# The next image's normalisation inside the attention and projection steps

### What does this kernel compute?

```
m = mean(x, channels); s = var(x, channels)
xn  = (x - m) / sqrt(s + 1e-6)
qkv = conv1x1(xn, w_qkv)
agg = conv1x1(conv5x5(qkv, w_dw, per channel), w_pw, per group)
q, k, v of [qkv, agg]:  q, k = relu(q), relu(k)
a   = (v k^T) q / (sum of (k) q + 1e-15)            # per group of 8 channels
x   = x + batchnorm(conv1x1(a, w_proj))
t   = tokens(x);  h = (t - mean(t)) / sqrt(var(t) + 1e-5)
e   = argmax(softmax(h gate_w + gate_b))             # one expert of 8, by rank within its capacity
x   = image(t + prob * (relu(h w1[e] + b1[e]) w2[e] + b2[e]))
```

### What does the change do?

The first image is normalised before the loop, and its first qkv product is run there (`lead_in`). In the steps of each image but the last, step `s` also does the mean, the square, the variance, the inverse root and the multiplication for a tile of the next image, and the last two steps and the end run the eight windows of the next image's first qkv product. The last image has a list of its own without these. The variance of a tile is taken in four products of 32 output columns each, over 128 points each; its root and reciprocal are taken per tile over 128 x 128 elements, and four products broadcast it. The squares lie in the buffers `toep` that GpSimd fills for the convolution, so GpSimd waits for the last inverse of an image before it starts on its matrices. One of the two `xt` buffers now holds the next image's tile and the other the tile that is added to the projection. The variance uses a bank of the ring `T`.

```diff
 def layer_norm(ph):
-    for u in range(NT + 1):
+    for u in range(NT + 2):
+        if u >= 2:
+            ph["inverse"](u - 2)
         if u < NT:
             ph["mu"](u)
-        if u == 5:
-            ph["recip"](0)
-        if u:
+            ph["square"](u)
+        if 1 <= u <= NT:
             ph["var"](u - 1)
-        if u == 4:
-            ph["root"](0)
-        if u in (6, 7):
-            for v in range(2):
-                ph["norm"](2 * (u - 6) + v)
-    ph["root"](1)
-    ph["recip"](1)
-    for u in range(4, NT):
-        ph["norm"](u)
+        if u >= 2:
+            ph["norm"](u - 2)
+
+def lead_in(ph):
+    layer_norm(ph)
+    for w in range(NT):
+        ph["window"](0, w)
 
-def image(ph):
-    ph["ln"]()
-    ph["qkv"](0)
+def image(ph, more):
     ph["tr"](0)
...
     for s in range(NT + 3):
         if s % 2 == 0 and s + 2 < NT:
             ph["den"](s // 2 + 1)
-        if s >= 3:
-            ph["count"](s - 3)
         if s < NT:
             ph["attend"](s)
+        if more and 1 <= s <= NT:
+            ph["inverse"](s - 1)
+        if more and s < NT:
+            ph["mu"](s)
         if s % 2 == 0 and s + 2 < NT:
             ph["recip"](s // 2 + 1)
+        if more and 1 <= s <= NT:
+            ph["norm"](s - 1)
+        if more and s == 0:
+            ph["square"](s)
         if 1 <= s <= NT:
             ph["proj"](s - 1)
+        if more and s < NT:
+            ph["var"](s)
+        if more and s > NT:
+            for w in ((0, 1), (2, 3, 4, 5))[s - NT - 1]:
+                ph["window"](0, w)
         if 2 <= s < NT + 2:
             ph["moments"](s - 2)
             ph["logit"](s - 2)
         if s >= 3:
+            ph["count"](s - 3)
             ph["rank"](s - 3)
+    if more:
+        for w in (6, 7):
+            ph["window"](0, w)
...
-        std = [kt[0:8, i * 256:(i + 1) * 256] for i in range(2)]
+        std = [kt[:, 4096 + i * 128:4224 + i * 128] for i in range(2)]
...
-        sq = [cif[:, 8 * YW + i * 1024:8 * YW + 1024 + i * 1024].rearrange("p (k n) -> p k n", k=KC) for i in range(2)]
+        sq = [toep[:, i, :, :, :].rearrange("p g q m -> p (g q m)").rearrange("p (k n) -> p k n", k=KC) for i in range(2)]
...
             with pool.Fori(0, B) as b:
+                hold(pool, inv_done, b * NT + NT)
                 for t_ in range(NCHUNK):
...
                 def var(u):
-                    for h in range(2):
-                        at = 7 - (2 * (u % 4) + h)
-                        for k in range(KC):
-                            last = mm(Sb[u // 4][0:8, 0:256], c_["row7"][:, at:at + 8], sq[u % 2][:, k, 256 * h:256 * h + 256],
-                                      start=u % 4 + h + k == 0, stop=u % 4 + h + k == 5)
-                    last.then_inc(ss_done, 1)
+                    pe.wait_ge(sq_done, count_of(b, u) + 1)
+                    o, done = tbank(b, ("var", u))
+                    for k in range(KC):
+                        for j in range(4):
+                            last = mm(o[32 * j:32 * j + 32, 0:128], mean_w[:, 0:32], sq[u % 2][:, k, 128 * j:128 * j + 128],
+                                      start=k == 0, stop=k == 1)
+                    last.then_inc(done, 1)
 
                 def norm(u):
-                    if u % 4 == 0:
-                        pe.wait_ge(inv_done, b * 2 + u // 4 + 1)
+                    pe.wait_ge(inv_done, count_of(b, u) + 1)
                     o, done = bank(b, ("norm", u))
-                    for h in range(2):
-                        r = 2 * (u % 4) + h
-                        last = mm(o[:, 256 * h:256 * h + 256], ident[0:8, r:r + 1].to_broadcast([8, 128]), std[u // 4],
+                    for j in range(4):
+                        last = mm(o[:, 128 * j:128 * j + 128], ident[:, 32 * j:32 * j + 1].to_broadcast([128, 128]), std[u % 2],
                                   start=True, stop=True)
                     last.then_inc(done, 1)
...
                         mm(o[:, 128:YW], xb[:, 1, rows], gated_id, start=False, stop=True).then_inc(done, 1)
+                        if more and j == 0:
+                            ln["norm"](s)
...
                     for j in range(4):
                         o, done = tfull(act, b, ("proj", s, j))
                         A(y1[s % 2][:, j, :], o[:, 0:YW], ACT.Copy).then_inc(done, 1)
+                        if more and s + 1 < NT and j == 0:
+                            ln["square"](s + 1)
                         if s and j == 1:
                             root2(s - 1)
...
+            lead_in(norms(None))
+            with dve.Fori(0, B - 1) as b:
+                one_image(b, True)
+            one_image(B - 1, False)
```

More of the change, by code:

```diff
@@ L40 @@
 _at = 0
-for _name, _n in (("ident", 128), ("gmask", 128), ("gm16", 16), ("carry0", NE), ("rev", NE), ("row7", 15),
+for _name, _n in (("ident", 128), ("gmask", 128), ("gm16", 16), ("carry0", NE), ("rev", NE),
                   ("slot_id", 4), ("block_at", NE * NSB), ("upto", NE * NE), ("step", NIT)):
@@ L48, with __init__, __call__, arrived @@
 class Ring:
[L51 to L57, removed]
+    def __init__(self, size, lead, body, last):
+        assert len(lead) % size == 0 and len(body) % size == 0
+        self.size, self.per, base = size, len(body) // size, len(lead) // size
+        place = lambda keys, first: {k: (n % size, first + n // size) for n, k in enumerate(keys)}
+        self.lead, self.body, self.last = place(lead, 0), place(body, base), place(last, base + (B - 1) * self.per)
+    def __call__(self, b, key):
+        if b is None:
+            return self.lead[key]
+        if isinstance(b, int) and b == B - 1:
+            return self.last[key]
+        bank, n = self.body[key]
+        return bank, b * self.per + n
+    def arrived(self, b, key):
+        bank, n = self.body[key]
+        assert n - self.per == self.lead[key][1] and bank == self.lead[key][0]
+        return bank, b * self.per + (n - self.per)
 def nothing(*_):
@@ L155, in psum_rings, with banks @@
-    return Ring(3, main), Ring(2, turn)
+    def banks(more):
+        main, turn = [], []
+        ph = dict(inverse=nothing, square=nothing, recip=nothing, prep=nothing, out=nothing, vka=nothing, den=nothing,
+                  moments=nothing, logit=nothing, count=nothing, rank=nothing,
+                  mu=lambda u: main.append(("mu", u)), norm=lambda u: main.append(("norm", u)),
+                  var=lambda u: turn.append(("var", u)),
+                  window=lambda t, w: main.append(("qkv", t, w)),
+                  qkv=lambda t: main.extend(("qkv", t, w) for w in range(NT)),
+                  tr=lambda t: turn.extend(("tr", t, m) for m in range(NTR)),
+                  conv=lambda t, half: turn.extend(("ct", t, p - 1) for p in range(4 * half, 4 * half + 4)
+                                                   if p and CHUNKS[t][0] != "q"),
+                  flush=lambda t: turn.append(("ct", t, 7)),
+                  attend=lambda s: main.extend(("inv", s, c) for c in range(4)),
+                  fold=lambda step: turn.extend(("fold", c) for c in range(4 * step)),
+                  proj=lambda s: turn.extend(("proj", s, j) for j in range(4)))
+        if more is None:
+            lead_in(ph)
+        else:
+            image(ph, more)
+        return main, turn
@@ L158, in mixer_and_dispatch @@
+    lead, body, last = banks(None), banks(True), banks(False)
+    return Ring(3, lead[0], body[0], last[0]), Ring(2, lead[1], body[1], last[1])
 def mixer_and_dispatch(nc, keep, D):
@@ L297, in mixer_and_dispatch, with x_arrived, count_of, grid_ready @@
         chain = sem("chain")
-        XT = Ring(2, [("ln", u) for u in range(NT)] + [("proj", u) for u in range(NT)])
+        def x_arrived(b, u):
+            return (xt_in[u % 2], u // 2 * 16 + 16) if b is None else (xt_in[0], b * 128 + (4 + u) * 16 + 16)
+        def count_of(b, u):
+            return u if b is None else (b + 1) * NT + u
         def full(eng, b, key):
-            bank, n = G[key]
-            eng.wait_ge(g_full[bank], b * G.per + n + 1)
+            bank, n = G(b, key)
+            eng.wait_ge(g_full[bank], n + 1)
             return Gb[bank], g_out[bank]
         def tfull(eng, b, key):
-            bank, n = T[key]
-            eng.wait_ge(t_full[bank], b * T.per + n + 1)
+            bank, n = T(b, key)
+            eng.wait_ge(t_full[bank], n + 1)
             return Tb[bank], t_out[bank]
         def emptied(eng, b, key):
-            bank, n = G[key]
-            hold(eng, g_out[bank], b * G.per + n + 2)
+            bank, n = G(b, key)
+            hold(eng, g_out[bank], n + 2)
         def temptied(eng, b, key):
[L318 to L323, removed]
+            bank, n = T(b, key)
+            hold(eng, t_out[bank], n + 2)
+        def grid_ready(eng, b, t_, windows=(NT - 3, NT - 2, NT - 1)):
+            for w in windows:
+                bank, n = G(b, ("qkv", t_, w)) if t_ else G.arrived(b, ("qkv", 0, w))
```

(204 more changed lines are left out.)

26 lines of the change are left out of this document (9 added, 17 removed).

### Where does the old version spend its time?

The page is one execution under the profiler, slowest core; times in us unless marked ns, Lnnn a source line. Parts: engine busy times, 40 slices in busy tenths (PEclk is TensorE's granted clock), DMA queues, the critical chain, the costliest instruction groups (busy, mean ns, idle before and its releaser), DMA issues. The chain is left out here.

```text
span 6369.4 us, 97685 instructions
## 1 busy us (share of the span) xinstructions
PE 5591.1 (88%) x32740; PEld 4540.3 (71%) x32740; DVE 3473.2 (55%) x5639; ACT 2838.7 (45%) x4594; POOL 2321.5 (36%) x1883
## 2 busy tenths in 40 slices
PE   7978898898898889889888988987999999999975
PEld 4756677576577657657666775766888888888864
DVE  4545555554555555555555555544666666666652
ACT  2433343343344333333333333434676767676742
POOL 1322232232234123223322322323465656555550
PEclk9989999999999899989999999998999999999986
DMA  5853223314323322332332233133444444544329
GB/s 164 243 178 108 97 89 122 118 67 129 109 94 125 105 100 94 119 109 100 123 100 97 89 115 111 67 129 110 146 146 160 149 160 151 163 145 150 113 83 400
DMA packets 481573, 824.32 MB, mean 129 GB/s; under 512 B 53182, under 2 KB 341895, under 8 KB 479105
## 3 DMA queue, kind: packets, MB, share of 16 engines
q1 hardware_dynamic: 424064, 698.99, 33.6%
q0 software_dynamic: 39680, 86.67, 4.1%
q10 hardware_dynamic: 17408, 33.56, 1.4%
HBM read 510.93 MB, written 331.11 MB: 132 GB/s over the span
## 5 line engine op out<-in xcount | busy, mean ns | idle before, releaser
L495 POOL TENSOR_TENSOR toep<-dwt,pwt 128x512 f32<-128x512 f32 x512 | 671.7, 1319 | 1434.7 <-PE V L638 1422.3
L1308 PE MATMUL H<-rowt,w 128*128 128x512 f32 x3408 | 840.3, 404 | 56.2 <-ACT hid L1377 48.1
L1320 PE MATMUL Y<-w,hid 128*128 128x256 f32 x6816 | 820.0, 280 | 0.0
L1308 PEld LDWEIGHTS H<-rowt,w 128*128 128x128 f32 x3408 | 647.5, 193 | 226.4 <-ACT hid L1377 66.5
L1320 PEld LDWEIGHTS Y<-w,hid 128*128 128x128 f32 x6816 | 807.5, 188 | 0.1
L638 PE MATMUL V<-conv_hi_a,toep_hi_a 128*128 128x256 f32 x2048 | 626.1, 306 | 104.8 <-issue 79.8
L594 PE MATMUL G<-xn,wq 128*128 128x512 f32 x1536 | 688.1, 607 | 22.8 <-ACT xn L818 11.5
L638 PE MATMUL V<-conv_in,toep_hi_a 128*128 128x256 f32 x2048 | 600.4, 293 | 0.0
L594 PEld LDWEIGHTS G<-xn,wq 128*128 128x128 f32 x1536 | 295.8, 195 | 385.5 <-issue 373.2
L638 PEld LDWEIGHTS V<-conv_hi_a,toep_hi_a 128*128 128x128 f32 x2048 | 400.2, 195 | 137.7 <-issue 110.6
L1440 DVE TENSOR_TENSOR hid<-act_out,hid 128x512 fp32r<-128x512 f32 x568 | 371.5, 691 | 135.1 <-ACT hid L1377 134.7
(11 more groups left out here) (208 smaller groups left out, 11643.8 us busy)
## 6 DMA issues: line engine op xcount, KB each, us to landing
spill<-grid SPq DMA_DIRECT2D x192, 578.0 KB, 2.8
conv_in<-spill SPq DMA_DIRECT2D x384, 289.0 KB, 4.7
w1s<-in_w SPq DMA_DIRECT2D x71, 1024.0 KB
w2s<-in_w SPq DMA_DIRECT2D x71, 1024.0 KB, 5.8
xt<-in_x SPq DMA_DIRECT2D x128, 512.0 KB, 4.8
slots<-q SPq DMA_DIRECT2D x81, 536.0 KB, 9.9
rows<-slots SPq DMA_DIRECT2D x71, 536.0 KB, 3.6
q_rows<-qe SPq DMA_DIRECT2D x128, 256.0 KB, 2.3
```

Source lines behind the costliest of these rows:

```text
L495: nc.gpsimd.tensor_tensor(matrices(n // 2)[0][:, n % 2, :, :].rearrange("p q (c s) -> p q c s", c=8), dwt[:, t_ % 2, g, :].rearrange("p (q ...
L1308: last = mm(Hb[f % 4][:, :], w1[par][hw][:, k, 128 * f:128 * f + 128], rowt[par][hx][:, k, :], start=k + hw + hx == 0, stop=k + hw == 2)
L1320: last = mm(Yb[i][:, 256 * (j % 2):256 * (j % 2) + 256], hid[par][hh][:, f, 128 * j:128 * j + 128], w2[par][hw][:, f, :], start=f + hh + h ...
```

### What were the times without the change?

| | |
|---|---|
| Time, median of three runs | 6362.18 us |
| The profiled execution | 6371.21 us, span 6369.4 us |
| TensorE busy (PE) | 5591.1 us, 88% of the span |
| VectorE busy (DVE) | 3473.2 us, 55% |
| ScalarE busy (ACT) | 2838.7 us, 45% |
| GpSimd busy (POOL) | 2321.5 us, 36% |
| One image in the middle of the mixer (597 to 1114 us) | 517 us, TensorE busy 453.94 us, granted clock 0.94 |

### Faster or slower?

Faster: a run takes 3.0% less time than it did.

The changed kernel took 6175.35 us, the median of four runs (6164.53 to 6180.72), against 6362.07 us before: a ratio of 0.9695, 95% interval 0.9678 to 0.9711. That is 187 us less, where 162 us had been forecast. The profiled execution has a span of 6176.2 us.

A forecast was written before the change was run, and what follows sets the result against it. TensorE was taken to bound attention and projection, busy 101.21 of 108 us. A gain of 30 us an image less 7 for waits leaves 23, times seven 161 us: 6200 us, range 6140 to 6270.

The forecast's parts named there:

- What is taken out: Between images: the 75 us of normalisation and first qkv product go for seven of eight images; 14 us product, 3 waits remain.
- What it costs TensorE: Each attention and projection step: mean 1.74 us, variance and broadcast 0.9 each; about 3.5 us a step, 28 an image.
- What the chain of VectorE and ScalarE costs: In the steps: both run in order and wait for each other in the row statistics; 0.9 us a step, 7 an image.
- the strongest objection: In the steps: VectorE and ScalarE, not TensorE, set 21 us a step; 60 us more, about 6376 us; chance slower 0.05.
- the 23 us an image of the forecast: Per image: gain staying after 75 us become 45 by TensorE alone and 7 us come off for VectorE and ScalarE waits.

### Why the forecast direction and size held

The main cause of the measured outcome is the place of the work. With the new form of the normalisation kept and its work put back into one stretch between two images, the kernel took 0.9996 of the time before (0.9983 to 1.0009); with the work spread over the steps it took 0.9695. The stretch between the last projection of an image and the first transposition of the next fell from 78.6 to 17.5 us, and the granted clock in it rose from between 0.83 and 0.87 to 1.00. The cheaper form counts once the work is in the steps, but for less: with the variance's products issued three times there, which brought its cost to TensorE from 5.3 to 12.7 us an image (15.2 before the change), the ratio was still 0.9729. The old form was not tried in the steps; from that run, in which 3.5 of 7.4 us added to TensorE reached the time, I estimate that the 9.8 us saved on the variance are worth about 5 of the 28 us an image.

**What is taken out.** The forecast took 75 us out and left 17 for the first product and its waits. The stretch was 78.6 us, and 17.5 were left. This was right, and 3 us too small. It is worth splitting: with the first product put after the last rank, the stretch was 27.2 us, since TensorE then waits 6.4 us for the row statistics of the last tiles, and the product behind the waits takes 16.4 us instead of 14.6 at a granted clock of 0.81 over the stretch instead of 1.00. Between the counts the product fills the waits.

**What it costs TensorE.** The forecast was 3.5 us a step, 28 us an image, from the mean at the rate of a later product and an estimate of 0.9 us each for the variance and its broadcast. The sum came out near, its terms less so: the variance measured 0.65 us, the broadcast 1.05 and the mean mostly 1.96, and their groups add up to 30.6 us an image, durations that overlap a little with their neighbours'. The forecast had taken the broadcast before, 1.99 us, for one tile's, where it was two tiles'; the broadcast got no cheaper, and only the variance did. Attention and projection grew by 27.9 us an image, 25.6 of them TensorE's busy time; its idle time went from 19.6 to 21.8. So the time was given back as work.

**What the chain of VectorE and ScalarE costs.** This was the step that failed in size: the forecast took another 0.9 us a step, 7 us an image, for the two waiting on each other. By TensorE's idle time some 2.2 us of it came; its work accounts for the rest of the 27.9 us. VectorE also had some room: 1.35 us more in each of its steps cost 2.9 us an image out of 10.8, where the variance's products issued three times cost 3.5 out of 7.4, part of it hidden by a higher granted clock. That both pass on a part suggests that the steps are close to balance, and the strongest objection, steps of 21 us, was far off: they last 17.05 us in the mean of eight steps of the first image (136.4 us from the second tile's attention to the end of the last projection).

**What was not seen.** The first convolution of an image starts 14.4 us after the first transposition, before 9.6. Before the change GpSimd sent the last tiles' rows off and then built the first matrices while the next image was normalised, and was done 54 us before the first transposition. Now it reaches the first matrix 6.4 us after it. GpSimd's timeline in the kernel after, where line 568 scatters rows and line 553 builds the matrices:

```profile
634.11 0.98 POOL L568 DMA_INDIRECT slots<-ktf,sidx  x1 [0.30 <-issue]
...
639.13 1.05 POOL L568 DMA_INDIRECT slots<-ktf,sidx  x1 [0.89 <-issue]
...
643.05 0.98 POOL L568 DMA_INDIRECT slots<-ktf,sidx  x1 [0.30 <-issue]
644.12 2.09 POOL L553 TENSOR_TENSOR toep<-dwt,pwt 128x512 f32<-128x512 f32 x2
646.14 2.08 POOL L553 TENSOR_TENSOR q<-dwt,pwt 128x512 f32<-128x512 f32 x2
648.17 2.06 POOL L553 TENSOR_TENSOR toep<-dwt,pwt 128x512 f32<-128x512 f32 x2
```

GpSimd goes from the last scatter to the first matrix without a pause, so it is its queue that is late, not the new wait for the last inverse root, which VectorE took at 608.02 us. With the product after the last rank GpSimd starts on the matrices 5.3 us before the transposition, and the 14.4 us fall to 10.4. The other 0.8 us of the 4.8 are not the matrices': the new form alone in the old place also took 10.4 us here, with its matrices begun 20 us before the transposition.

By parts: the 23 us an image of the forecast, 7 more as attention and projection grew by 27.9 us and not by 35, 3 more as the stretch was longer, less 4.8 at the start of the convolution, make 28.2, where 28.4 were measured. Misses of opposite sign left 162 us near 187, so that the size is right in part by luck; the direction and the mechanism are not. The rest of the span is not the change's: the part behind the last projection, whose instructions are the same, lasted 1988 us before, 1997 after and 1982 to 1992 in the four experiments, a single execution each.

### What carries over to other kernels?

A stretch in which a chain of engines waits for one another gains little from cheaper instructions in it: a variance that cost TensorE a third of what it did left its waits as long as they were, 19 us an image, at a lower granted clock, and earned nothing in the whole. Put into steps that one engine nearly fills, the same work cost about the time that it takes on that engine, and most of the waiting of its old place went: here 61.0 us out and 27.9 back. Before moving it, follow every engine's queue into the stretch that vanishes: whatever was done there for free, here the first matrices of the convolution, becomes a wait.

### What did the runs show of the hardware?

VectorE's subtraction for the first matrices, 1.23 us where GpSimd was idle (in the kernel before, and in the two runs with the first product after the last rank), took 3.91 to 3.99 us in all seven images of the kernel after, where GpSimd multiplied at the same time. VectorE's timeline in the kernel after, with the first product of the convolution from the timeline of all engines:

```profile
647.41 3.91 DVE L1095 TENSOR_TENSOR toep_lo<-toep,toep_hi_a 128x1024 fp32r<-128x1024 f32 x1 [1.86 <-ACT toep_hi_a L901]
651.24 2.09 DVE L1099 TENSOR_TENSOR conv_in<-conv_in,conv_hi_a 128x578 fp32r<-128x578 f32 x3
652.12 0.57 PE L698 MATMUL V<-conv_hi_a,toep_hi_a 128*128 128x256 f32 x1 [6.89 <-DVE conv_in L1099]
653.26 1.21 DVE L1095 TENSOR_TENSOR toep_lo_a<-q,toep_hi_a 128x1024 fp32r<-128x1024 f32 x1
```

It started inside one pair of GpSimd's multiplications and ended at 651.32 us, 1.09 us after the next pair, while GpSimd's pairs kept their 2.06 to 2.09 us. With the product after the last rank the two do not meet so, and the same subtraction never took more than 2.12 us. About 2.7 of the 4.8 us lost at the convolution's start are this; that is worked out from the two durations and was not tested by itself. In one image of the run with the longer VectorE work it went the other way: the subtraction took 1.91 us, and GpSimd's next pair 3.58 us instead of 2.06. The Trainium skill, "SBUF — State Buffer", section "Who interferes with whom", says that a tensor_tensor of VectorE with both inputs in SBUF contends with GpSimd's reads, that the shared port is an exclusive lock, and that the order of issue decides which of the two waits. The trace agrees that one of the two waits, and shows the wait last over two GpSimd instructions and more.

The four products of 32 output columns side by side passed 128 points of all four quarters, sixteen instructions, in 0.65 us, 0.04 us each, where the broadcast's eight of 128 columns took 1.05, 0.13 us each, and both show some 0.28 us from the start to the end of one. The Trainium skill, "TensorEngine Tiling (Array Packing)", section "When to Use Tiling", gives column tiling by four for an LHS free dimension of 32, here the 32 columns of the weights. The trace agrees that the four overlap. Issued three times over, the 32 instructions added to a step cost 8.2 us in the first image's eight steps, about 1.0 us a step, by the busy time of the group.
